# The second pass of a gated cross-attention block: the layer's bias row added to the reloaded x by GpSimd, in place of two TensorE products of ones

## Chip, cores and metric

The kernel runs on one core of a Trainium2 chip. The metric is the device time of one execution in microseconds (us), the median of several runs. Engines: TensorE (PE in the rows), VectorE (DVE), ScalarE (ACT), GpSimd (POOL) and SyncE (SP), whose queue issues all DMA transfers.

## What is computed

The reference, cut to what matters here. The input x is 16 x 256 rows of 256; the two gates are tanh of a scalar.

```python
def _ffn(x, g, be, W1, b1, W2, b2):
    y = _layernorm(x, g, be)
    y = jax.nn.silu(y @ W1 + b1)
    y = y @ W2 + b2
    return y + x
...
xr = _ffn(x, g1, be1, W1a, b1a, W1b, b1b)
y = xr * dcwhz
y = _ffn(y, g2, be2, W2a, b2a, W2b, b2b)
...
x = x + jnp.tanh(g_xattn[0]) * _L0_xattn_ref(ctx_1024, _layernorm(x, axis=-1), ...)
x = x + jnp.tanh(g_ffn[0]) * _L0_ffn_ref(_layernorm(x, axis=-1), ...)
```

dcwhz is a long convolution of the context. The last line is a layer of experts: each token's 8 heads are routed to 2 of 16 small networks each. The change concerns b2b, the bias of the second _ffn's output, 256 numbers, the same for every row of x.

## The kernel before

The 4096 rows are worked on in eight blocks of 512, a block being a tile of 128 partitions x 1024 columns (four groups of 256). The program has no scheduler: each engine runs a stream written out by hand, and semaphores tie them. It has four stretches.

1. To about 184 us: the taps of the convolution, the context, and the **first pass**, the first _ffn over the eight blocks (j = 0 to 7 in `layer1` and `layer2`), with the convolution (`conv`, `flip`) between its parts. The filters come by many loads from `wpd` (L351).
2. About 184 to 300 us: the **second pass**, a loop of eight steps s, with j = 8 + s. A block's result of the first pass, multiplied by the convolution (`gate`), is normalised, turned, multiplied by W2a (`layer1`), put through silu and multiplied by W2b (`layer2`). The result is added to a copy of x that is loaded a second time.
3. From 300 us: the loop over 256 head groups and experts (`up`, `down`, `finish`), to the end.
4. Beside stretch 2, one or two steps behind: the third norm, the heads and the logits of the blocks that are done.

All products are made of three half-precision ones (`THREE`), which is why each value is split into a high and a low half. `layer1_lo` on GpSimd (L1624) makes the low half of the silus, which `layer2` on TensorE waits for (`g_slo`).

In step s of the second pass the engines do this, in this order:

- TensorE: `layer2` of block s-1 (L599, L607), the turn of the third norm of block s-2 (L563), `layer1` of block s (L590), the logits (L693), the heads (L682), the turn of the next gated block. `layer2` begins with two products of a matrix of ones with the bias row (L599), one for each half of PB, that set the bias in all four groups; the 48 products of L607 add to it. Before it TensorE waits for `v_out` and from step 4 on for `v_rd`, which frees PB.
- VectorE: turn's low half (L906), the statistics of block s+1 (`gated_stats`, L923, L930, L936), `norm_shift` (L949, 128x4), steps of the routing of block 0 (`ROUTE0`, L1151 to L1192), `second_out` of block s-1 (L1126), the low half of the third turn, `third_stats`, `second_sum` of block s (L1120), `less_max` (L1137, L1140), `heads_lo` (L1028), `norm_shift` of the third norm.
- ScalarE: the third norm (L1472), in step 5 two exponentials (L1488), the gated norm of block s+1 (L1472), the high half of the third turn (L1441), eight silus (L1449, L1452), the heads' high half (L1466).
- GpSimd: the power -0.5 for the gated norm of block s+1 (`power`, L1618, 128x4), two low halves, the power for the third norm, two low halves, and in steps 0 to 2 the gate of block s+5 (L1634).

The tie between two of them is this. The power waits for VectorE's L936; `norm_shift` waits for the power; the gated norm on ScalarE waits for `norm_shift`. VectorE's queue stands at L949 meanwhile.

The output of the pass is put together on VectorE in two instructions:

```python
def second_sum(b):
    xs = XS[b % 2]
    ve.wait_ge(l_x[1][b % 2], 16 * (b // 2 + 1))
    ve.scalar_tensor_tensor(out=xs, in0=XR[...], scalar=GXS, in1=xs,
                            op0=ALU.mult, op1=ALU.add).then_inc(v_sum, 1)
```

and `second_out`, which adds PB times GXS (tanh of the gate, over 64) to XS. x is loaded into XS by SP (`load_x`, L339) one step ahead, after `second_out` has freed it. `RB` holds a row of 256 numbers in every partition; before the change it is the last layer's bias row, scaled by GpSimd (L1675) and added to the output's rows in the expert loop (`add_row`, L1628).

Of the kernel before, what the change touches and what calls it, by code (L numbers as in the profile page):

```python
# [7 lines left out]
ALU = mybir.AluOpType  # L8
# [5 lines left out]
NB = 8  # L14
# [108 lines left out]
def flamingo_kernel(nc, xd, ctxT, peT, wp1, wp2, win, w1a, w1b, w2a, w2b, wm, wo,  # L123
                    ew1, ew2, eb, cols, rows, ident, ramp, tvec, ones, out):
    with ExitStack() as ctx:

        def sb(name, cols_, dt=F32):
            return ctx.enter_context(nc.sbuf_tensor(name, [128, cols_], dt))

        def sem(name):  # L130
            return ctx.enter_context(nc.semaphore(name))
# [10 lines left out]
        EW1 = sb("EW1", 2048, F16)  # L142
        EW2 = sb("EW2", 512)
        CV = sb("CV", C_N)
        BR = sb("BR", 512, F16)
        RB = sb("RB", 256)
        ON = sb("ON", 512, F16)
        ID = sb("ID", 128)
# [6 lines left out]
        wtd = nc.dram_tensor("wtd", [NB, 128, 512], F32, kind="Internal")  # L155

        RZ = W2["l"][:, 0:1536].bitcast(F32)
        RVS = WK[0:33, 10240:10752]
        G1S, G2S = ([SM[:, 8 + 2 * j + k:9 + 2 * j + k] for k in range(2)] for j in range(2))
        GX, GF, GXS, GFS = SM[:, 2:3], SM[:, 3:4], SM[:, 4:5], SM[:, 5:6]  # L160
        XS = [WK[:, 1024 * i:1024 * i + 1024] for i in range(2)]
# [104 lines left out]
        s_tl = [sem(f"s_tl{b}") for b in range(NB)]  # L266
        s_zx = [sem(f"s_zx{u}") for u in range(4)]
        s_out = [sem(f"s_out{u}") for u in range(2)]
        s_wt = [sem(f"s_wt{b}") for b in range(NB)]
        l_wb = [sem(f"l_wb{i}") for i in range(4)]  # L270

        p_hid, p_tap, p_ctx, p_turn, p_l1, p_l2 = (sem("p_" + n) for n in ("hid", "tap", "ctx", "turn", "l1", "l2"))
# [19 lines left out]
        g_half, g_zero, g_one, g_zpow, g_pow = (sem("g_" + n) for n in ("half", "zero", "one", "zpow", "pow"))  # L292
        g_slo, g_gate = (sem("g_" + n) for n in ("slo", "gate"))
        g_br, g_bo, g_xo, g_ac, g_cm = (sem("g_" + n) for n in ("br", "bo", "xo", "ac", "cm"))

        def pt_freed(kind, i, k):
            return {"turn": (v_lo, 2 * i + k + 1), "conv": (v_dc, NC),
# [37 lines left out]
        def sync_program(sp):  # L335
# [35 lines left out]
            sp.dma_start(ID[:, :], ident).then_inc(l_id, 16)  # L371
            load_context(1)
            sp.dma_start(XR[:, 0:1024], by_part(w1a)).then_inc(l_w1a, 16)
            sp.dma_start(RVS, rows[0:33, 768:1280]).then_inc(l_rv, 16)
            load_context(2)
            load_context(3)
            load_x(0, 1)
# [17 lines left out]
            sp.wait_ge(p_ctx, 4)  # L395
            sp.dma_start(XR[0:98, 6144:8192], ew1).then_inc(l_w2, 16)
            sp.dma_start(EBF, eb).then_inc(l_w2, 16)
            sp.dma_start(RB[:, :], rows[:, 1280:1536]).then_inc(l_bo, 16)

            def swap_context(u):  # L400

# [48 lines left out]

            def keep_weights(b):
                sp.wait_ge(v_wt, b + 1)
                sp.dma_start(wtd.ap()[b, :, :], weighed(b)).then_inc(s_wt[b], 16)

            def spread_weights(m):

                b, g, e = iteration(2 * m)
                if m >= 4:
                    sp.wait_ge(v_mul, 2 * m - 6)
                if e == 0 and g == 0:  # L460
                    sp.wait_ge(s_wt[b], 16)
                for q in range(4):
                    src = bass.AP(tensor=wtd, offset=(128 * b + 32 * q + 16 * g + e) * 512, ap=[[0, 32], [512, 2], [1, 512]])
                    sp.dma_start(WB[m % 4][32 * q:32 * q + 32, :].rearrange("p (e n) -> p e n", e=2), src).then_inc(l_wb[m % 4], 16)

            def store(b, u):
# [2 lines left out]
                sp.dma_start(out[r0:r0 + 256, :].rearrange("(t p) n -> p t n", p=128),  # L469
                             OB[u].rearrange("p (t n) -> p t n", t=2)).then_inc(s_out[u], 16)  # L470

            keep_weights(0)
            for m in range(4):
                if m == 2:
# [22 lines left out]
        def tensor_program(pe):  # L497
# [96 lines left out]
            def layer2(j, w, halfway=None):  # L594

                o = [PB[:, 256 * t:256 * t + 256] for t in range(4)]
                bias = BR[:, 256 * (j // NB):256 * (j // NB) + 256].unsqueeze(1).broadcast_to([128, 2, 256])
                for h in range(2):
                    pe.matmul(PB[:, 512 * h:512 * h + 512].rearrange("p (t n) -> p t n", t=2), ON[:, 0:128], bias,  # L599
                              start=True, stop=False)  # L600
                for k in range(4):
                    if k == 2 and halfway:
                        halfway()
                    pe.wait_ge(g_slo, 4 * j + k + 1)
                    for t in range(4):
                        for a, b in THREE:
                            m = pe.matmul(o[t], S[b][:, 512 * k + 128 * t:512 * k + 128 * t + 128],  # L607
                                          w[a][:, 1024 + 256 * k:1024 + 256 * k + 256],
                                          start=False, stop=(k == 3 and t % 2 == 1 and a + b == THREE[2]))
                m.then_inc(p_l2, 1)  # L610

            def conv(c, s):
# [274 lines left out]
        def vector_program(ve):  # L887
# [228 lines left out]

            def second_sum(b):
                xs = XS[b % 2]
                ve.wait_ge(l_x[1][b % 2], 16 * (b // 2 + 1))
                ve.scalar_tensor_tensor(out=xs, in0=XR[:, 1024 * b:1024 * b + 1024], scalar=GXS, in1=xs,  # L1120
                                        op0=ALU.mult, op1=ALU.add).then_inc(v_sum, 1)

# [490 lines left out]
        def pool_program(po_):  # L1613

            def power(i):
                o, n = 160 + 48 * (i % 3) + 32, 8 if i < NB else 4
                po_.wait_ge(v_ep, i + 1)
                po_.tensor_tensor(SM[:, o:o + n], SM[:, o:o + n], SM[:, 6:7].broadcast_to([128, n]), ALU.pow).then_inc(g_pow, 1)  # L1618

            def layer1_lo(j, tiles=range(4)):  # L1620
                for n in tiles:
                    sh, sl = (S[h][:, 512 * n:512 * n + 512] for h in "hl")
                    po_.wait_ge(a_silu, 4 * j + n + 1)
                    po_.tensor_tensor(sl, SF[n], sh, ALU.subtract).then_inc(g_slo, 1)  # L1624

            def add_row(x):
                x = x.rearrange("p (t n) -> p t n", n=256)
                return po_.tensor_tensor(x, x, RB[:, :].unsqueeze(1).broadcast_to(list(x.shape)), ALU.add)  # L1628

            def gate(b):  # L1630
                xr = XR[:, 1024 * b:1024 * b + 1024]
                po_.wait_ge(v_out, b + 1)
                po_.wait_ge(v_dc, NC)
                po_.tensor_tensor(xr, xr, DC[:, 1024 * b:1024 * b + 1024], ALU.mult).then_inc(g_gate, 1)  # L1634

            po_.memset(ON[:, :], 1.0).then_inc(g_one, 1)
            po_.memset(SM[:, 6:7], -0.5).then_inc(g_half, 1)
            po_.memset(whf, 0.0).then_inc(g_zero, 1)
            po_.memset(BR[:, :], 0.0).then_inc(g_zero, 1)
            po_.wait_ge(g_half, 1)  # L1640
            power(0)
            po_.wait_ge(g_pow, 1)
            po_.wait_ge(a_br, 1)
            po_.tensor_tensor(BR[32:33, :], RVS[32:33, :], BR[32:33, :], ALU.subtract).then_inc(g_br, 1)
            po_.wait_ge(g_br, 1)
            power(1)
            layer1_lo(0)
            power(2)
            po_.wait_ge(v_zep, 1)
            po_.tensor_tensor(zr, zr, SM[:, 6:7].broadcast_to([128, 16]), ALU.pow).then_inc(g_zpow, 1)  # L1650
            for s in range(1, NB - 1):
                layer1_lo(s)
                if s + 2 < NB:
                    power(s + 2)
            layer1_lo(7, range(1))
            power(norm2(0))
            layer1_lo(7, range(1, 4))
            power(norm2(1))
            gate(3)
            gate(4)  # L1660
            for s in range(NB):
                if 1 <= s < NB - 1:
                    power(norm2(s + 1))
                layer1_lo(8 + s, range(2))
                if s >= 1:
                    power(norm3(s - 1))
                layer1_lo(8 + s, range(2, 4))
                if s + 5 < NB:
                    gate(s + 5)
            power(norm3(7))  # L1670
            for n in range(N + 1):
                if n == 2:
                    po_.wait_ge(l_bo, 16)
                    po_.wait_ge(a_tanh, 1)
                    po_.tensor_scalar(RB[:, :], RB[:, :], GF, None, ALU.mult).then_inc(g_bo, 1)  # L1675
                if n < N and n % 32 in (14, 18, 22, 26):
                    b, t = n // 32, (n % 32 - 14) // 4
                    if n == 14:
                        po_.wait_ge(g_bo, 1)
                        po_.wait_ge(a_n3, 7)  # L1680
                    add_row(XR[:, 1024 * b + 256 * t:1024 * b + 256 * t + 256]).then_inc(g_xo, 1)
                if n >= 1:
                    m = n - 1
                    b, g, e = iteration(m)
                    if m == N - 2:
                        break
                    if e:
                        po_.wait_ge(v_mul, m + 1)
                        if e > 1:
                            po_.wait_ge(*summed(m - 1))  # L1690
                        po_.tensor_tensor(AC[g], AC[g], PR[m % 3], ALU.add).then_inc(g_ac, 1)  # L1691
                    elif m:
                        b, g, e = iteration(m - 1)
                        hi, lo = (combined(b, g)[h][:, :] for h in "hl")
                        po_.wait_ge(v_cm, 2 * b + g + 1)
                        po_.tensor_tensor(lo, AC[g], hi, ALU.subtract).then_inc(g_cm, 1)
# [81 lines left out]
```

## Time and profile before

| what | us |
|---|---|
| median of 3 runs | 804.97 |
| lowest and highest | 803.25, 807.3 |
| the profiled execution's own time | 805.38 |
| its span in the trace | 803.6 |
| TensorE busy, of the span | 770.5 (96%) |
| ScalarE busy | 668.9 (83%) |
| VectorE busy | 524.4 (65%) |
| GpSimd busy | 499.3 (62%) |

The profile is of one execution. A busy share is a mean over stretches that are bound by different things, so the second pass has to be looked at by itself. The chain that ended last is followed back from the last instruction to what released it, and tells which engine's delay would have moved the end. An instruction's idle time with its releaser says who was waited for. The granted clock is a share of TensorE's full 2.4 GHz.

### The profile page before, as it was taken

To read this page: it belongs to the slowest core of one execution; us is meant where nothing else is said; L and a number is where in the kernel's file an instruction comes from. 1 tells how busy PE (TensorE), PEld (TensorE's weight loads), DVE (VectorE), ACT (ScalarE), POOL (GpSimd) and SP (SyncE) were. 2 spreads that over 40 slices of the span, in tenths; PEclk is the share of its full clock that TensorE was granted. 3 is DMA by queue.
4 is the path that set the end of the run, shared out by engine and by line. 5 is a ranking of instruction groups with operands and counts; after the bars stand their busy time and mean duration, and the time that the engine had idled before them with its cause. 6 is when DMAs were issued, how large, how long until landed. Compare 5 with 4: busy or idle time off the path is not lost.

```text
span 803.6 us, 23892 instructions
## 1 busy us (share of the span) xinstructions
PE 770.5 (96%) x9972; PEld 396.9 (49%) x9972; DVE 524.4 (65%) x988; ACT 668.9 (83%) x840; POOL 499.3 (62%) x389
## 2 busy tenths in 40 slices
PE   9999789889999998998999999999999999999997
PEld 4667456646676664333343444443444543444533
DVE  5998854557688985684665664664664665664445
ACT  4464854445878878799999999999999999999995
POOL 1374332028764451586788788787787787787674
PEclk9999999989999999999999999999999999999999
DMA  8990599951133316556455555555555555455552
GB/s 285 220 252 30 126 194 189 193 120 34 53 80 89 91 46 161 144 142 164 142 167 150 162 157 161 151 159 165 155 162 149 157 160 165 150 170 148 163 154 67
DMA packets 85971, 117.06 MB, mean 146 GB/s; under 512 B 13123, under 2 KB 65475, under 8 KB 85764
## 3 DMA queue, kind: packets, MB, share of 16 engines
q1 hardware_dynamic: 85864, 115.55, 54.9%
q8 instruction: 78, 1.28, 0.7%
q14 instruction: 29, 0.24, 0.1%
HBM read 101.28 MB, written 6.94 MB: 135 GB/s over the span
## 4 chain that ended last, share of the span: by engine, by line
PE 68%; DVE 10%; ACT 8%; DMA 5%; SPq 4%; issue 3%; POOL 1%; POOLq 0%; DVEq 0%; ACTq 0%
PE PB L801 27%; PE PA L789 18%; PE PT L789 9%; SPq L351 4%; PE PA L590 3%; PE PB L607 3%; DMA RA<-wpd 3%; PE PB L823 2%; DVE WK L906 2%; DVE SM L923 1%; DMA WK<-in_eb 1%; ACT WK L1472 1%; PE PT L682 1%; ACT WK L1452 1%; ACT WK L1596 1%
## 5 line engine op out<-in xcount | busy, mean ns | idle before, releaser
L1691 POOL TENSOR_TENSOR WK<-WK 128x512 f32<-128x512 f32 x238 | 321.9, 1352 | 103.1 <-DVE WK L1342 96.0
L1596 ACT ACTIVATE WK<-PA 128x1024 f32<-128x1024 f32 x349 | 354.2, 1109 | 9.1 <-PE PA L789 9.1
L801 PE MATMUL PB<-WK,EW 128*32 128x512 f32 x2040 | 267.2, 595 | 0.4 <-DVE WK L1342 0.4
L789 PE MATMUL PA<-RA,EW 98*32 98x512 f16 x2800 | 202.8, 380 | 0.8 <-ACT WK L1596 0.8
L1596 ACT ACTIVATE WK<-PT 128x1024 f32<-128x1024 f32 x163 | 181.7, 1115 | 1.2 <-PE PT L789 1.1
L1624 POOL TENSOR_TENSOR WK<-WK 128x512 f16<-128x512 f32 x64 | 79.5, 1254 | 130.1 <-ACT WK L1452 128.8
L789 PEld LDWEIGHTS PA<-RA,EW 98*32 98x32 f16 x2800 | 75.7, 96 | 145.6 <-issue 83.1
L789 PE MATMUL PT<-RA,EW 98*32 98x512 f16 (+1 forms) x1312 | 100.5, 378 | 4.2 <-ACT WK L1596 2.8
L801 PEld LDWEIGHTS PB<-WK,EW 128*32 128x32 f32 x2040 | 66.8, 111 | 47.9 <-DVE WK L1342 0.9
L1342 DVE SCALAR_TENSOR_TENSOR WK<-PB,CV,W2h 128x512 f32<-128x512 f32 x64 | 48.0, 751 | 52.0 <-PE PB L801 52.0
L1342 DVE SCALAR_TENSOR_TENSOR WK<-PB,CV,DC 128x512 f32<-128x512 f32 x64 | 48.0, 751 | 49.4 <-PE PB L801 48.8
L1342 DVE SCALAR_TENSOR_TENSOR WK<-PB,CV,W1h 128x512 f32<-128x512 f32 x64 | 48.0, 750 | 44.1 <-PE PB L801 43.8
L1342 DVE SCALAR_TENSOR_TENSOR WK<-PB,CV,W2l 128x512 f32<-128x512 f32 x63 | 47.3, 750 | 44.3 <-PE PB L801 44.3
L789 PEld LDWEIGHTS PT<-RA,EW 98*32 98x32 f16 x1312 | 36.2, 96 | 71.5 <-issue 38.2
L1449 ACT ACTIVATE WK<-PA,CV 128x512 f16<-128x512 f32 x64 | 44.2, 690 | 24.0 <-PE PA L590 23.4
L1618 POOL TENSOR_TENSOR SM<-SM 128x4 f32<-128x4 f32 (+1 forms) x24 | 33.2, 1385 | 40.4 <-DVE SM L936 22.5
L1452 ACT ACTIVATE WK<-PA,CV 128x512 f32<-128x512 f32 x64 | 44.2, 691 | 0.0
L607 PE MATMUL PB<-W2h,WK 128*128 128x256 f16 x256 | 42.5, 273 | 0.9 <-POOL WK L1624 0.9
L607 PE MATMUL PB<-W1h,WK 128*128 128x256 f16 x256 | 42.6, 273 | 0.5 <-issue 0.5
L590 PE MATMUL PA<-WK,W1h 128*128 128x512 f16 x128 | 38.7, 384 | 0.0
L590 PE MATMUL PA<-WK,W2h 128*128 128x512 f16 x128 | 38.1, 379 | 0.0
L1089 DVE TENSOR_REDUCE DC<-PB 128x256 f32<-128x512 f32 x28 | 19.2, 690 | 28.0 <-PE PB L647 28.0
(220 smaller groups left out, 1081.8 us busy)
## 6 DMA issues: line engine op xcount, KB each, us to landing
RA<-wpd SPq DMA_DIRECT2D x128, 134.1 KB, 5.1
W1h<-wtd SPq DMA_DIRECT2D x128, 128.0 KB, 2.8
DC<-wtd SPq DMA_DIRECT2D x128, 128.0 KB, 2.8
W2h<-wtd SPq DMA_DIRECT2D x128, 128.0 KB, 2.8
W2l<-wtd SPq DMA_DIRECT2D x128, 128.0 KB, 2.7
WK<-in_x SPq DMA_DIRECT2D x15, 512.0 KB, 4.1
RA<-DC SPq DMA_DIRECT2D x96, 64.0 KB, 2.0
out<-WK SPq DMA_DIRECT2D x16, 256.0 KB, 2.8
```

The source lines that it names most:

```text
L351: sp.dma_start(slot(c)[p0:p0 + K1, :, :, :].rearrange("p q i n -> p (q i) n"), src).then_inc(l_T[c % TR], 16)
L590: m = pe.matmul(pa, w[a][:, 512 * k + 128 * n:512 * k + 128 * n + 128], xt[b][:, 512 * k:512 * k + 512], start=(i == 0), stop=(i == 5))
L607: m = pe.matmul(o[t], S[b][:, 512 * k + 128 * t:512 * k + 128 * t + 128], w[a][:, 1024 + 256 * k:1024 + 256 * k + 256], start=False, stop= ...
L789: m = pe.matmul(pre(k)[32 * j:32 * j + 32, w * q:w * q + w], EW1[0:98, 128 * e + 32 * j:128 * e + 32 * j + 32], TS[0:98, h, t0:t0 + w], st ...
L801: m = pe.matmul(o[32 * q:32 * q + 32, :], EW2[:, 32 * e:32 * e + 32], hb[:, 512 * q:512 * q + 512], start=True, stop=True)
L1342: ve.scalar_tensor_tensor(out=dst, in0=po("down", n), scalar=col(C_B2 + e), in1=WB[n // 2 % 4][:, 512 * (n % 2):512 * (n % 2) + 512], op0= ...
L1449: ac.activation(S["h"][:, 512 * n:512 * n + 512], pa, ACT.Silu, scale=1.0 / SC, bias=col(bcol + n))
L1452: ac.activation(SF[n], pa, ACT.Silu, scale=1.0 / SC, bias=col(bcol + n)).then_inc(a_silu, 1)
L1596: ac.activation(HB[n % NH][:, 1024 * p:1024 * p + 1024], pre(k)[:, :], ACT.Gelu, scale=1.0 / (SC * SC)).then_inc(a_gelu, 1)
L1618: po_.tensor_tensor(SM[:, o:o + n], SM[:, o:o + n], SM[:, 6:7].broadcast_to([128, n]), ALU.pow).then_inc(g_pow, 1)
L1624: po_.tensor_tensor(sl, SF[n], sh, ALU.subtract).then_inc(g_slo, 1)
L1691: po_.tensor_tensor(AC[g], AC[g], PR[m % 3], ALU.add).then_inc(g_ac, 1)
```

## The change

In the second pass TensorE's two products with the bias row are left out, and the first of the three products of each half of PB starts the sum. The bias row, times tanh of the gate, is kept in RB from the end of the first pass and added by GpSimd to the whole block of reloaded x, in place, by a new `x_and_bias(b)`. `second_sum` waits for that (`g_xb`) and no longer for the load. On GpSimd, the row is scaled before the first power of the second pass; the addition of block 0 takes the place of gate 4; that of block s comes in step s right after the power of the gated norm of block s+1 (in step 7, where there is no such power, after the low halves of step 6); and the gates 4 to 7 are done at the ends of steps 0 to 3 where gates 5 to 7 were at those of 0 to 2. SP loads the last layer's row into RB only after the eighth addition, ahead of the first block's routing weights. BR is half as wide.

```diff
-        BR = sb("BR", 512, F16)
+        BR = sb("BR", 256, F16)
...
-            sp.dma_start(RVS, rows[0:33, 768:1280]).then_inc(l_rv, 16)
+            sp.dma_start(RVS, rows[0:33, 768:1024]).then_inc(l_rv, 16)
...
-            sp.dma_start(RB[:, :], rows[:, 1280:1536]).then_inc(l_bo, 16)
+            sp.dma_start(RB[:, :], rows[:, 1024:1280]).then_inc(l_bo, 16)
...
+            sp.wait_ge(g_xb, NB)
+            sp.dma_start(RB[:, :], rows[:, 1280:1536]).then_inc(l_bo, 16)
             keep_weights(0)
...
-                bias = BR[:, 256 * (j // NB):256 * (j // NB) + 256].unsqueeze(1).broadcast_to([128, 2, 256])
-                for h in range(2):
+                bias = BR[:, :].unsqueeze(1).broadcast_to([128, 2, 256])
+                for h in range(2 if j < NB else 0):
...
-                                          start=False, stop=(k == 3 and t % 2 == 1 and a + b == THREE[2]))
+                                          start=(j >= NB and k == 0 and t % 2 == 0 and a + b == THREE[0]),
+                                          stop=(k == 3 and t % 2 == 1 and a + b == THREE[2]))
...
             def second_sum(b):
                 xs = XS[b % 2]
-                ve.wait_ge(l_x[1][b % 2], 16 * (b // 2 + 1))
+                ve.wait_ge(g_xb, b + 1)
...
+            def x_and_bias(b):
+
+                if b == 0:
+                    po_.wait_ge(g_bo, 1)
+                po_.wait_ge(l_x[1][b % 2], 16 * (b // 2 + 1))
+                add_row(XS[b % 2]).then_inc(g_xb, 1)
...
             layer1_lo(7, range(1))
+            po_.wait_ge(l_bo, 16)
+            po_.wait_ge(a_tanh, 1)
+            po_.tensor_scalar(RB[:, :], RB[:, :], GX, None, ALU.mult).then_inc(g_bo, 1)
             power(norm2(0))
             layer1_lo(7, range(1, 4))
             power(norm2(1))
             gate(3)
-            gate(4)
+            x_and_bias(0)
             for s in range(NB):
                 if 1 <= s < NB - 1:
                     power(norm2(s + 1))
+                if s:
+                    x_and_bias(s)
                 layer1_lo(8 + s, range(2))
                 if s >= 1:
                     power(norm3(s - 1))
                 layer1_lo(8 + s, range(2, 4))
-                if s + 5 < NB:
-                    gate(s + 5)
+                if s + 4 < NB:
+                    gate(s + 4)
             power(norm3(7))
...
-                    po_.wait_ge(l_bo, 16)
+                    po_.wait_ge(l_bo, 32)
...
-                        po_.wait_ge(g_bo, 1)
+                        po_.wait_ge(g_bo, 2)
```

A further edit puts the eight semaphores `s_wt` into one that counts.

How this stands in GpSimd's stream, from the last powers ahead of the second pass into step 1. SM rows of 128x4 are the powers, XR<-XR,DC the gates, WK<-WK 128x512 the low halves. Before (L1618 power, L1624 low half, L1634 gate):

```order
L1618 TENSOR_TENSOR SM<-SM 128x4 [waits v_ep]
L1624 TENSOR_TENSOR WK<-WK 128x512 [waits a_silu] x3
L1618 TENSOR_TENSOR SM<-SM 128x4 [waits v_ep]
L1634 TENSOR_TENSOR XR<-XR,DC 128x1024 [waits v_dc,v_out] x2
L1624 TENSOR_TENSOR WK<-WK 128x512 [waits a_silu] x4
L1634 TENSOR_TENSOR XR<-XR,DC 128x1024 [waits v_dc,v_out]
L1618 TENSOR_TENSOR SM<-SM 128x4 [waits v_ep]
L1624 TENSOR_TENSOR WK<-WK 128x512 [waits a_silu] x2
L1618 TENSOR_TENSOR SM<-SM 128x4 [waits v_ep]
L1624 TENSOR_TENSOR WK<-WK 128x512 [waits a_silu] x2
L1634 TENSOR_TENSOR XR<-XR,DC 128x1024 [waits v_dc,v_out]
```

And changed (lines stand 4 to 11 further down: L1622 power, L1628 low half, L1645 gate, L1632 the new addition to x, WK<-WK,RB; L1669 the scaling of the row):

```order
L1669 TENSOR_SCALAR RB<-RB,SM 128x256 [waits a_tanh,l_bo]
L1622 TENSOR_TENSOR SM<-SM 128x4 [waits v_ep]
L1628 TENSOR_TENSOR WK<-WK 128x512 [waits a_silu] x3
L1622 TENSOR_TENSOR SM<-SM 128x4 [waits v_ep]
L1645 TENSOR_TENSOR XR<-XR,DC 128x1024 [waits v_dc,v_out]
L1632 TENSOR_TENSOR WK<-WK,RB 128x1024 [waits l_x10,g_bo]
L1628 TENSOR_TENSOR WK<-WK 128x512 [waits a_silu] x4
L1645 TENSOR_TENSOR XR<-XR,DC 128x1024 [waits v_dc,v_out]
L1622 TENSOR_TENSOR SM<-SM 128x4 [waits v_ep]
L1632 TENSOR_TENSOR WK<-WK,RB 128x1024 [waits l_x11]
L1628 TENSOR_TENSOR WK<-WK 128x512 [waits a_silu] x2
L1622 TENSOR_TENSOR SM<-SM 128x4 [waits v_ep]
```

Gate 4 has gone one place back, the addition of block 0 stands where it was, and the addition of block 1 stands between the power of step 1 and that step's first low halves. Steps 2 to 6 have the same pattern.

On TensorE, the start of `layer2` in step 4, behind the turn of the gated block (L563, changed L566). Before:

```order
L563 MATMUL PA<-ID,WK 128x128 [waits a_silu]
L563 MATMUL PA<-ID,WK 128x128 x3
L599 MATMUL PB<-BR,ON 128x512 [waits v_rd,v_out]
L599 MATMUL PB<-BR,ON 128x512
L607 MATMUL PB<-W2h,WK 128x256 [waits g_slo]
L607 MATMUL PB<-W2h,WK 128x256
```

And changed:

```order
L566 MATMUL PA<-ID,WK 128x128 [waits a_silu]
L566 MATMUL PA<-ID,WK 128x128 x3
L610 MATMUL PB<-W2h,WK 128x256 [waits g_slo,v_rd,v_out]
L610 MATMUL PB<-W2h,WK 128x256
L610 MATMUL PB<-W2l,WK 128x256
```

The two rows PB<-BR,ON are gone, and the first product of W2b now carries their waits as well as its own.

On SP's queue, between the spreading of the heads of block 5 (RA<-DC) and the first block's routing weights, in the changed kernel:

```order
L442 DMA RA<-DC 32x2x512 [waits a_hh]
L442 DMA RA<-DC 32x2x512 x7
L474 DMA RB<-in_rows 128x256 [waits g_xb]
L454 DMA wtd<-DC 128x512 [waits v_wt]
L465 DMA W1h<-wtd 32x1024 [waits s_wt]
```

The row RB<-in_rows is new there; the rows around it are as before.

## Rows read from the trace of the kernel before

**Rows 1.** Busy time by stretch: from:to, length, PE, PEld, DVE, ACT, POOL, PEclk, DMA.

```profile
236.00:252.00 16.00, 16.00 (x127) 10.98 (x128) 14.61 (x35) 11.73 (x23) 7.70 (x7) 1.00 0.34 84
```

**Rows 2.** The chain that ended last: start, length, engine, tile, line.

```profile
163.77 5.69 DMA RA<-wpd
...
198.46 0.17 DVE SM L949
...
240.85 1.02 POOL SM L1618
...
241.89 0.03 DVE SM L949
...
256.90 1.03 ACT DC L1488 x2
...
284.14 0.59 PE PB L599 x2
...
299.35 0.69 ACT DC L1466
```

**Rows 3.** Timeline of TensorE: start, length, line, tiles, count [idle before it <- releaser].

```profile
235.99 0.59 PE L599 MATMUL PB<-BR,ON 128*128 128x512 f16 x2 [0.38 <-DVE DC L1140]
...
236.42 0.38 PE L607 MATMUL PB<-W2h,WK 128*128 128x256 f16 x2
```

**Rows 4.** Single lines of GpSimd: count, ns minimum/median/maximum, first and last start.

```profile
L1634 POOL TENSOR_TENSOR XR<-XR,DC x5: 2344/2347/2367, 183.7 to 223.0; 128x1024 f32<-128x1024 f32 x5
...
L1628 POOL TENSOR_TENSOR XR<-XR,RB x32: 722/735/1244, 348.1 to 786.0; 128x256 f32<-128x256 f32 x32
...
L1675 POOL TENSOR_SCALAR RB<-RB,SM x1: 930/930/930, 313.0 to 313.0; 128x256 f32<-128x256 f32 x1
```

**Rows 5.** Timelines of VectorE and GpSimd, around shifts with GpSimd idle.

```profile
226.48 0.16 DVE L949 SCALAR_TENSOR_TENSOR SM<-SM 128x4 f32<-128x4 f32 x1 [1.12 <-POOL SM L1618]
...
231.00 1.16 POOL L1624 TENSOR_TENSOR WK<-WK 128x512 f16<-128x512 f32 x1 [4.55 <-ACT WK L1452]
...
257.72 0.16 DVE L949 SCALAR_TENSOR_TENSOR SM<-SM 128x4 f32<-128x4 f32 x1 [1.12 <-POOL SM L1618]
```

**Rows 6.** SP's timeline, and landing times of loads between 195 and 300 us.

```profile
229.66 0.59 SPq L339 DMA_DIRECT2D WK<-in_x  x1
...
WK<-in_x SPq DMA_DIRECT2D x6, 512.0 KB, 3.8
```

**Rows 7.** Timelines of VectorE and GpSimd where both are at work.

```profile
178.25 1.11 DVE L949 SCALAR_TENSOR_TENSOR SM<-SM 128x4 f32<-128x4 f32 x1 [1.12 <-POOL SM L1618]
...
183.71 2.35 POOL L1634 TENSOR_TENSOR XR<-XR,DC 128x1024 f32<-128x1024 f32 x1
...
184.30 1.77 DVE L949 SCALAR_TENSOR_TENSOR SM<-SM 128x4 f32<-128x4 f32 x1
...
186.00 1.64 DVE L1106 SCALAR_TENSOR_TENSOR XR<-RA,SM,PB 128x256 f32<-128x256 f32 x4
...
186.01 2.36 POOL L1634 TENSOR_TENSOR XR<-XR,DC 128x1024 f32<-128x1024 f32 x1
...
206.13 1.15 POOL L1624 TENSOR_TENSOR WK<-WK 128x512 f16<-128x512 f32 x1
...
206.19 1.11 DVE L949 SCALAR_TENSOR_TENSOR SM<-SM 128x4 f32<-128x4 f32 x1 [3.12 <-POOL SM L1618]
```

**Rows 8.** Timelines of ScalarE, SP and VectorE at the pass's two ends.

```profile
179.65 2.06 ACT L1472 ACTIVATE WK<-XR,SM 128x256 f32<-128x256 f32 x4
...
308.51 0.58 SPq L453 DMA_DIRECT2D wtd<-DC  x1
...
316.03 0.75 DVE L1342 SCALAR_TENSOR_TENSOR WK<-PB,CV,W1h 128x512 f32<-128x512 f32 x1 [4.06 <-PE PB L801]
```

**Rows 9.** TensorE's timeline, and busy times with the clock, after a wait.

```profile
310.09 0.75 PE L682 MATMUL PT<-WK,WMh 128*128 128x512 f16 x2 [1.74 <-DVE WK L906]
...
310.00:313.00 3.00, 2.91 (x8) 1.09 (x9) 1.90 (x10) 2.44 (x3) 0.96 (x1) 0.57 0.41 139
```

More of the change, by code:

```diff
@@ L157, in flamingo_kernel @@
         RZ = W2["l"][:, 0:1536].bitcast(F32)
-        RVS = WK[0:33, 10240:10752]
+        RVS = WK[0:33, 10240:10496]
         G1S, G2S = ([SM[:, 8 + 2 * j + k:9 + 2 * j + k] for k in range(2)] for j in range(2))
@@ L268, in flamingo_kernel @@
         s_out = [sem(f"s_out{u}") for u in range(2)]
-        s_wt = [sem(f"s_wt{b}") for b in range(NB)]
+        s_wt = sem("s_wt")
         l_wb = [sem(f"l_wb{i}") for i in range(4)]
@@ L294, in flamingo_kernel @@
         g_br, g_bo, g_xo, g_ac, g_cm = (sem("g_" + n) for n in ("br", "bo", "xo", "ac", "cm"))
+        g_xb = sem("g_xb")
         def pt_freed(kind, i, k):
@@ L452, in keep_weights @@
                 sp.wait_ge(v_wt, b + 1)
-                sp.dma_start(wtd.ap()[b, :, :], weighed(b)).then_inc(s_wt[b], 16)
+                sp.dma_start(wtd.ap()[b, :, :], weighed(b)).then_inc(s_wt, 16)
             def spread_weights(m):
@@ L460, in spread_weights @@
                 if e == 0 and g == 0:
-                    sp.wait_ge(s_wt[b], 16)
+                    sp.wait_ge(s_wt, 16 * (b + 1))
                 for q in range(4):
```

## The prediction

> **What bounds the kernel now.** The page's chain of waits gives 68% of the span to TensorE, nearly all in the expert loop (L801, L789) after 315 us, which the change leaves alone. The second pass, 184 to 300 us, is what matters. By busy time of stretches TensorE is full there: 16.00 of 16 us in the step from 236 us, with VectorE at 14.61 [rows 1]. That suggests that every product removed is time won. The chain in order of time says otherwise [rows 2]. In the steps from 197 to 283 us it runs VectorE (statistics, L936), GpSimd (the power, L1618), VectorE (the shift, L949), then ScalarE's norm (L1472) or on along VectorE: at 198.46, 241.89 and four more times with the same pieces. TensorE is on it only from 284.14 us, when the last full step's products start, to 299.35, where ScalarE takes over. A gap shows the same: before the bias product at 235.99 TensorE had waited 0.38 us for VectorE [rows 3]. TensorE is nearly as long as the chain, but is not the chain.
>
> **The products removed.** Two products per block, eight blocks. From the start of a pair to that of the next product is 236.42 - 235.99 = 0.43 us [rows 3], so 8 x 0.43 = 3.4 us leave TensorE. In steps 1 to 6 the freed time becomes a longer wait for VectorE or GpSimd, which arrive no earlier: zero. At 284.14 the pair is on the chain [rows 2]: -0.43. The pair of the eighth block lies beside ScalarE's third norms and gelus: zero. The first pass keeps its products; the narrower copies of the bias lie at its start, and the chain there is that of the filter loads, the last of which lands at 169.46 [rows 2]: zero.
>
> **The addition itself.** x_and_bias reads two SBUF operands, 128x1024. The nearest row is the gate, same engine, operation and size: 2.35 us; the 256-column row addition takes 0.73, and four of them 2.9 [rows 4]. I take 2.35. GpSimd has room: between the power at 225.44 and its next work at 231.00 it idles 4.55 us [rows 5], and the reloaded x is there: that of block 4 is issued at 229.66, takes 3.8 us at the median and is wanted only after the power of 240.85 [rows 2, 6]. VectorE asks for the sum last in its step. So counted by engine time alone the addition is free. The cost is in where it starts.
>
> **What stands behind the power.** The addition is the instruction right after the power. GpSimd starts its next instruction 0.04 us before the power's recorded end, VectorE's shift comes 0.02 us after it. Where GpSimd already had an instruction there, the trace shows what happens [rows 7]: at 206.13 a 1.15 us subtraction starts, at 206.19 the shift of four columns, and the shift takes 1.11 us instead of 0.16, up to the subtraction's end. At 178.25 the same, 1.11. At 184.30 the shift meets the gate of 183.71 and takes 1.77 us, up to that gate's end at 186.06. With GpSimd idle it takes 0.16 [rows 5]. So an addition of 2.35 us that wins the start by 0.06 us holds the shift until it ends: power's end - 0.04 + 2.35 + 0.02 = 2.33 us after the power, against 0.19 before. That is **2.14 us later**, in each step in which a power of a gated norm is followed by the addition: x_and_bias 1 to 6, six steps. Behind the shift on VectorE wait the route steps and second_out, and on ScalarE the gated norm of 2.08 us and all activations queued after it. Each of the six shifts is on the chain or within 0.1 us of it (in the step from 252 us ScalarE's exponentials end at 257.93, the shift at 257.88 [rows 2, 5]), so each delay goes through whole: 6 x 2.14 = **12.8 us**. second_out itself (L1126) has one operand in PSUM; VectorE's four first_out instructions, of that kind too, began with a gate at 186.0 and were done at 187.64, 0.7 us before it [rows 7], so I charge it nothing.
>
> The Trainium skill speaks against this change (SBUF — State Buffer, "Who interferes with whom"): a VectorE instruction with two SBUF inputs and a GpSimd instruction that reads SBUF exclude each other, and the one that issues first holds the port for its whole length. The shifts of rows 7 agree with it. By a mere sharing of bandwidth each shift would lose at most its own 0.16 us again, and the six would cost 1.0 instead of 12.8. The skill also says (Perfetto Trace Analysis, "GPSIMD Engine Instruction") that a GpSimd span is unreliable and start-to-start spacing is to be used: from 183.71 to 186.01 that is 2.30 for a gate, and the six would give 12.5. Nothing below uses this.
>
> **The rest.** x_and_bias(0) takes the place of gate 4, same length, and VectorE waits for it as for that gate: zero. Addition 7 runs after 285.8 us, with no power before it; it can hold a route step (L1184, at 287.6) by 0.5 us while VectorE has 0.3 to spare and TensorE leads: zero. Gate 7 now ends step 3 of GpSimd: 237.6 + 2.35 = 239.95, and the power waits until 240.85 anyway: zero. Scaling the row in front of the first power (0.93 us by the later one [rows 4]) is different: the shift of 178.25 waited for the first power, ScalarE's gated norm at 179.65 came 0.3 us after the shift's end, and the following powers and gates queue behind: between 0 and 0.93, I take **+0.8** [rows 7, 8]. The second load of the row goes on SP's queue ahead of the store of the weights at 308.51 and makes the spreads about 0.6 us later (an issue there takes 0.58); the first instruction to use them had waited 4.06 us for TensorE's product, until 316.03 [rows 8]: zero, at most 0.6.
>
> **Sum**, against the profiled execution's 805.38: 12.8 + 0.8 - 0.4 = +13.2, 818.6. The median of the three runs is 0.4 lower than that execution, so I say **818.2 us**, 1.6% slower. What this measurement can tell from no change is about 0.5%, 4.0 us: the bounds are 800.9 and 809.0.
>
> **Rivals.**
> - *The shift gets in first.* If waiting for the load's semaphore delays the addition's start by more than 0.06 us, the shift takes 0.16 us and the addition fills the idle 4.55 us. Then +0.8 - 0.4: 805.4, no change. For it: the race is close, and a load's semaphore in that place is in no row. Against: the subtraction of rows 7 also waits for a semaphore that is long set, and was ahead both times. Where the shift wins only some of the six, each win takes 2.1 off 818.2.
> - *TensorE is the bound.* If the products are on the path in all eight blocks and nothing is held, 3.4 us go: 801.6, faster, at the edge of what can be told. For it: 16.00 of 16 us busy. Against: the wait of rows 3 and the chain. It decides only if the shifts are not held and VectorE, 14.61 of 16 busy plus 1.12 of waiting for the power, could follow; that leaves VectorE 0.3 us.
> - *The clock.* TensorE will now wait about 2.5 us in each step, in one or two pieces. After its wait of 1.74 us that ended at 310.09 the granted clock was 0.57 over 310 to 313 us [rows 9], mostly its lower level of 1.2 GHz. Such a fall costs it 3 x 0.43 = 1.3 us of work, some 1.5 with its last part. A step would be 18 us long for 15.5 of work, so falls in steps 1 to 6 are hidden; one in front of the products of 284.14 is on the path: up to +1.5, 819.7, and with late spreads 820.3.
> - *The load is late.* Then GpSimd stands in front of the low halves that TensorE needs. It has 8 us in hand (229.66 + 3.8 = 233.5 against 241.8) [rows 2, 6]; no row speaks for it.
>
> **How the numbers follow.** The shift held in all or nearly all six steps, with or without falls of the clock: 0.84, from 811 (half the holds at full price, 6.4 + 0.8 - 0.4 = 6.8, gives 811.8) to 821.5. The shift first: 0.11. TensorE the bound: 0.04, of which half beyond 0.5%. A late load or another stall above 821.5: 0.01. The range 811.0 to 821.5 leaves out the middle two and some of the edges. Faster by over 0.5%: 0.03. Within: 0.12. Slower: 0.85.
>
> **What would show it.** In the changed profile the shift after each power of a gated norm should take about 2.3 us in six steps, beside an addition of 2.35 us with a start 0.06 us before it. Steps should be 18 us apart instead of 16, VectorE's other work unchanged, TensorE's idle time in the second pass up by some 16 us (12.8 + 3.4), the expert loop just moved. The prediction is wrong if the shifts read 0.16 us, if they read 2.3 and the steps still start 16 us apart, or if the expert loop's length changes.

## The result, and the profile after

The changed kernel takes 818.06 us at the median (815.27 to 822.88, 6 runs) against 804.2 for the kernel before (802.53 to 808.26, 6 runs): 1.0183 times as long, with a 95% interval of 1.015 to 1.0217. The prediction was 818.2, within 811.0 to 821.5. The profiled execution took 820.48 us, its span is 818.7 against 803.6.

Lines of kernel.py are 3 to 16 further down in the changed kernel: the shift is L953 (before L949), the power L1622 (L1618), the gate L1645 (L1634), second_out L1130 (L1126), the products of W2b L610 (L607). The addition has the line of `add_row`, L1632.

The page's chain of waits, by engine and line. TensorE's part falls from 68% to 64%, and VectorE's shift, which had no line of its own before, is there with 2%:

```profile
PE 64%; DVE 10%; issue 8%; ACT 6%; SPq 6%; DMA 4%; POOL 2%; POOLq 0%; DVEq 0%; ACTq 0%
PE PB L805 26%; PE PA L793 18%; PE PT L793 9%; SPq L352 4%; PE PB L610 3%; PE PB L827 2%; PE PA L593 2%; DVE SM L953 2%; DVE WK L910 2%; PE PT L686 2%; DMA WK<-in_eb 1%; ACT WK L1476 1%; ACT WK L1456 1%; DVE SM L927 1%; DMA wpd<-RA 1%
```

The second pass in one stretch of each kernel, from the first product with W2b in `layer2` of the last first-pass block (the one behind the two products of ones) to the first expert product that reads a gelu (178.72 to 314.92 before, 180.88 to 330.28 after). Columns as in [rows 1]; first before, then after:

```profile
178.72:314.92 136.20, 132.65 (x1010) 88.82 (x1012) 106.55 (x239) 104.68 (x182) 75.40 (x56) 0.99 0.27 72
```

```profile
180.88:330.28 149.40, 132.59 (x993) 87.92 (x995) 120.78 (x239) 104.61 (x182) 94.95 (x65) 0.98 0.24 65
```

136.20 us became 149.40: **+13.2**. TensorE was busy for the same 132.6 us in it, though it had 3.4 us less to do (a fall of its clock and the way busy time is counted, below), and stood idle 16.8 us instead of 3.6. VectorE's busy time rose by 14.2 us though its instructions are the same in number (239): that is time in which an instruction was issued and held. GpSimd's rose by 19.5, of which the eight additions of 2.35 are 18.8; each window has one scaling of a row, and the new one lies just ahead of it, at 179.24. The rest of the profiled difference lies outside: the first pass ended 2.2 us later, with its filter loads, and this start of the second pass lies between 175.7 and 182.8 us in the profiles of this study without order between the kernels; the expert loop was 0.3 us shorter.

The six shifts behind the powers of gated norms, on VectorE's timeline (start, length, what it waited for). They answer to the 0.16 us of [rows 5]:

```profile
201.45 2.30 DVE L953 SCALAR_TENSOR_TENSOR SM<-SM 128x4 f32<-128x4 f32 x1 [1.13 <-POOL SM L1622]
...
217.00 2.30 DVE L953 SCALAR_TENSOR_TENSOR SM<-SM 128x4 f32<-128x4 f32 x1 [1.12 <-POOL SM L1622]
...
233.78 2.30 DVE L953 SCALAR_TENSOR_TENSOR SM<-SM 128x4 f32<-128x4 f32 x1 [1.12 <-POOL SM L1622]
...
251.36 2.31 DVE L953 SCALAR_TENSOR_TENSOR SM<-SM 128x4 f32<-128x4 f32 x1 [1.12 <-POOL SM L1622]
...
269.33 2.31 DVE L953 SCALAR_TENSOR_TENSOR SM<-SM 128x4 f32<-128x4 f32 x1 [1.12 <-POOL SM L1622]
...
288.17 2.31 DVE L953 SCALAR_TENSOR_TENSOR SM<-SM 128x4 f32<-128x4 f32 x1 [1.12 <-POOL SM L1622]
```

And GpSimd's power and addition beside the fourth of them:

```profile
250.32 1.01 POOL L1622 TENSOR_TENSOR SM<-SM 128x4 f32<-128x4 f32 x1 [0.91 <-DVE SM L940]
251.29 2.36 POOL L1632 TENSOR_TENSOR WK<-WK,RB 128x1024 f32<-128x1024 f32 x1
```

The addition starts at 251.29, 0.04 us before the power's end at 251.33; the shift is issued at 251.36 and ends at 253.67, 0.02 after the addition. The powers started at 197.42, 210.83, 225.44, 240.85, 256.68 and 273.36 us before and at 200.40, 215.96, 232.74, 250.32, 268.29 and 287.13 now. From one to the next the delay grows by 2.15, 2.17, 2.17, 2.14 and 2.16.

TensorE's waits from the heads of step 3 to the logits of step 4, three of them where [rows 3] had one:

```profile
240.11 0.60 PE L686 MATMUL PT<-WK,WMh 128*128 128x512 f16 x2 [1.12 <-DVE WK L910]
...
245.40 0.38 PE L610 MATMUL PB<-W2h,WK 128*128 128x256 f16 x2 [1.65 <-issue]
...
257.69 0.23 PE L697 MATMUL PB<-EBh,DC 128*128 128x64 f16 x2 [0.84 <-DVE XR L1130]
```

It waits for the third turn's low half, then, where the bias product had been, 1.65 us for what frees PB (the profile names no releaser; VectorE's L1144, which reads PB last, ends at 245.29), and then for second_out in front of the logits.

### The profile page after: what moved, and what is told of

It is laid out like the page before. It is cut to its first block, busy times and chain, and to the rows that moved or that the text cites. A ratio compares the mean times of both kernels' runs of the same rounds, so it can differ in the third digit from the quotient of the medians.

```text
span 818.7 us, 23875 instructions
## 1 busy us (share of the span) xinstructions
PE 771.3 (94%) x9956; PEld 388.3 (47%) x9956; DVE 538.2 (66%) x988; ACT 668.5 (82%) x840; POOL 518.3 (63%) x398
## 4 chain that ended last, share of the span: by engine, by line
PE 64%; DVE 10%; issue 8%; ACT 6%; SPq 6%; DMA 4%; POOL 2%; POOLq 0%; DVEq 0%; ACTq 0%
PE PB L805 26%; PE PA L793 18%; PE PT L793 9%; SPq L352 4%; PE PB L610 3%; PE PB L827 2%; PE PA L593 2%; DVE SM L953 2%; DVE WK L910 2%; PE PT L686 2%; DMA WK<-in_eb 1%; ACT WK L1476 1%; ACT WK L1456 1%; DVE SM L927 1%; DMA wpd<-RA 1%
## 5 line engine op out<-in xcount | busy, mean ns | idle before, releaser
L1628 POOL TENSOR_TENSOR WK<-WK 128x512 f16<-128x512 f32 x64 | 78.6, 1241 | 128.5 <-ACT WK L1456 127.2
L793 PEld LDWEIGHTS PA<-RA,EW 98*32 98x32 f16 x2800 | 72.3, 96 | 148.7 <-issue 92.9
L805 PEld LDWEIGHTS PB<-WK,EW 128*32 128x32 f32 x2040 | 63.8, 111 | 50.9 <-DVE WK L1346 0.9
L793 PEld LDWEIGHTS PT<-RA,EW 98*32 98x32 f16 x1312 | 34.5, 95 | 73.0 <-issue 43.3
L1622 POOL TENSOR_TENSOR SM<-SM 128x4 f32<-128x4 f32 (+1 forms) x24 | 34.4, 1433 | 39.0 <-DVE SM L940 20.0
L610 PE MATMUL PB<-W2h,WK 128*128 128x256 f16 x256 | 44.0, 279 | 7.9 <-issue 5.1
L610 PE MATMUL PB<-W1h,WK 128*128 128x256 f16 x256 | 42.5, 273 | 1.2 <-issue 1.2
L1476 ACT ACTIVATE WK<-XR,SM 128x256 f32<-128x256 f32 x32 | 16.6, 590 | 31.2 <-DVE SM L953 31.2
L1093 DVE TENSOR_REDUCE DC<-PB 128x256 f32<-128x512 f32 x28 | 19.2, 691 | 29.6 <-PE PB L651 29.6
```

The source lines that it names most:

```text
L793: m = pe.matmul(pre(k)[32 * j:32 * j + 32, w * q:w * q + w], EW1[0:98, 128 * e + 32 * j:128 * e + 32 * j + 32], TS[0:98, h, t0:t0 + w], st ...
L805: m = pe.matmul(o[32 * q:32 * q + 32, :], EW2[:, 32 * e:32 * e + 32], hb[:, 512 * q:512 * q + 512], start=True, stop=True)
```

## Experiments

Theories at the start. **Port**: an addition that starts between the power and the shift holds the shift, and this makes nearly all of the loss. **GpSimd's time**: 2.35 us more of work in each step makes something late, wherever it stands. **TensorE**: the removed products, the moved gates, or falls of its clock matter. Besides the times I use one length of the profile that leaves out the two parts which vary by themselves (the first pass, and the stretch at 300 us, below): from the first product with W2b in `layer2` of the last first-pass block to the start of VectorE's last shift of the pass. It is read from one profile of each kernel. The fourth column is the part of the difference that has arisen when the first of the six shifts starts (19.74 us into the length before).

| kernel | this length, us | against before | of it ahead of the six shifts | median, us | ratio to before, 95% |
|---|---|---|---|---|---|
| before | 119.38 | | | | |
| changed | 132.85 | +13.5 | +0.8 | 818.06 | 1.0183 (1.015 to 1.0217) |
| e1 addition after shift | 123.01 | +3.6 | +1.8 | 806.51 | 1.0041 (1.0013 to 1.007) |
| e2 no additions | 119.48 | +0.1 | +0.6 | 805.2 | 1.0016 (0.9988 to 1.0044) |
| e3 two halves | 128.18 | +8.8 | +1.7 | 812.19 | 1.0107 (1.0055 to 1.0158) |
| e4 four quarters | 124.80 | +5.4 | +1.7 | 808.02 | 1.0044 (1.0019 to 1.0069) |
| e5 products out | 119.04 | -0.3 | +0.1 | 804.3 | 1.0 (0.9975 to 1.0024) |
| e6 placed | 118.47 | -0.9 | +0.1 | 803.68 | 0.999 (0.9972 to 1.0007) |
| e7 placed, free | 119.18 | -0.2 | +0.5 | 803.97 | 0.9985 (0.9963 to 1.0008) |
| e8 before, free | 120.15 | +0.8 | +0.5 | 803.88 | 0.9993 (0.9974 to 1.0013) |
| e9 memset | 119.76 | +0.4 | +0.7 | 805.45 | 1.0024 (0.9992 to 1.0055) |
| e10 ones kept | 133.10 | +13.7 | +0.8 | 817.46 | 1.0187 (1.0142 to 1.0233) |

Medians of the kernel before beside them: 804.7 (e1 to e4), 804.31 (e5 to e8), 803.94 (e9, e10).

The fourth column varies between 0.6 and 1.8 us among programs whose streams do not differ yet in that place (changed, e1 to e4, e9, e10). The rows show a tie there. One of VectorE's own gates (L1119, two SBUF inputs) and a low half of GpSimd (L1628) start at the same time to 0.01 us. In the changed kernel the gate took 1.21 us and the low half 2.22. In e1, and so in e3 and e4, it is the gate that takes long, and VectorE is late from there on:

```profile
184.20 2.25 DVE L1119 TENSOR_TENSOR XR<-XR,DC 128x1024 f32<-128x1024 f32 x1
```

```profile
184.21 1.16 POOL L1628 TENSOR_TENSOR WK<-WK 128x512 f16<-128x512 f32 x1
```

### The addition waits for the shift (e1)

```diff
                 if 1 <= s < NB - 1:
                     power(norm2(s + 1))
+                    po_.wait_ge(v_nb, norm2(s + 1) - 7)
                 if s:
                     x_and_bias(s)
```

> The changed kernel, with one wait more: additions 1 to 6 start only when VectorE's shift behind the same power is done. The addition is as long as before and stays in the same idle stretch of GpSimd. If the hold of the shift by the addition is the cause (2.14 us in each of six steps), the six shifts read about 0.16 us and 12.8 us go; in steps 4 and 6 the addition then runs into routing instructions with two SBUF inputs and holds them instead, about 1.6 and 1.9 us. Together 818.1 - 12.8 + 3.5 = 808.8 us. If the extra 2.35 us of GpSimd work per step or a late load of x is the cause, nothing is won: 818.

Measured: 806.51, ratio 1.0041. The same additions, six of them started 0.28 us after the power's end and not 0.04 us before it, and some 11 us are back (9.8 by the length). In step 3, VectorE and GpSimd (start, length):

```profile
232.37 0.16 DVE L953 SCALAR_TENSOR_TENSOR SM<-SM 128x4 f32<-128x4 f32 x1 [1.12 <-POOL SM L1622]
232.46 1.28 DVE L1130 SCALAR_TENSOR_TENSOR XR<-PB,SM,WK 128x1024 f32<-128x1024 f32 x1
```

```profile
232.61 2.35 POOL L1632 TENSOR_TENSOR WK<-WK,RB 128x1024 f32<-128x1024 f32 x1 [0.28 <-DVE SM L953]
```

The shift takes 0.16 us. second_out, issued 0.15 us before the addition, and the addition both take their usual time. In step 5 the addition is first by 0.43 us, and second_out is not held either:

```profile
265.20 2.36 POOL L1632 TENSOR_TENSOR WK<-WK,RB 128x1024 f32<-128x1024 f32 x1 [0.28 <-DVE SM L953]
```

```profile
265.63 1.27 DVE L1130 SCALAR_TENSOR_TENSOR XR<-PB,SM,WK 128x1024 f32<-128x1024 f32 x1
```

It has one operand in PSUM. This pair of rows was missing before. In steps 4 and 6 the addition holds a routing instruction with two SBUF inputs instead, which takes 0.69 us by itself:

```profile
249.32 2.02 DVE L1161 TENSOR_TENSOR W1l<-W1l,SM 128x512 f32<-128x512 f32 x1
...
281.31 2.47 DVE L1173 TENSOR_TENSOR W1l<-W1l,SM 128x512 f32<-128x512 f32 x1
```

1.33 and 1.8 us are lost there. With the row's 0.8 and the products' -0.4 that would be 3.5 of the 3.6 in the table, but the agreement is chance. By the starts of the shifts the 3.6 are 1.8 ahead of the first of them (the tie above), 1.33 in step 4, -1.0 in step 5, where the shift of the third norm takes 0.15 us in place of 1.16, and 1.5 behind the last (1.8 for the held instruction, -0.3 for the products). GpSimd's total time as the cause falls.

### No additions (e2)

Blocks 1 to 7 get no bias of the second layer here.

```diff
-            sp.wait_ge(g_xb, NB)
+            sp.wait_ge(g_xb, 1)
...
             def second_sum(b):
                 xs = XS[b % 2]
-                ve.wait_ge(g_xb, b + 1)
+                ve.wait_ge(l_x[1][b % 2], 16 * (b // 2 + 1))
+                if b == 0:
+                    ve.wait_ge(g_xb, 1)
...
-                if s:
-                    x_and_bias(s)
```

> The changed kernel without additions 1 to 7 (their blocks get no bias, VectorE's sum waits for the load itself); the products of ones stay out, the scaling of the row, addition 0 and the moved gates stay in. Held shifts as the cause: 818.1 - 12.8 = 805.3 us. If the removed products or the moved gates cost the time, 818.

Measured: 805.2, ratio 1.0016. The removed products, the moved gates and the scaling together make 0.1 us by the length, +0.6 ahead of the six shifts and -0.5 from there on, where the sum had +0.8 and -0.4. The loss is in the additions.

### The addition in two and in four instructions (e3, e4)

```diff
-                add_row(XS[b % 2]).then_inc(g_xb, 1)
+                w = 1024 // 2
+                for i in range(2):
+                    m = add_row(XS[b % 2][:, w * i:w * i + w])
+                m.then_inc(g_xb, 1)
```

e4 has `1024 // 4` and `range(4)`.

> The changed kernel with each addition in two instructions of 128x512. If an instruction of GpSimd holds the shift for its own length, the shift is let in after the first half (1.3 us): 1.07 us in place of 2.14 in steps 1, 2, 3 and 5; in steps 4 and 6 the second half also meets a routing instruction, about 2.2 and 1.5. Sum 8.0 in place of 12.8: 813.3 us. If the shift waits for all of GpSimd's work ahead of the next wait, or the loss goes with the engine's total time, 818 or a little more.

> The same in four instructions of 128x256, 0.70 us from start to start. Held by one instruction only: 0.5 us in steps 1, 2, 3 and 5, about 1.5 and 1.0 in steps 4 and 6, sum 4.5: 809.8 us, though GpSimd works longer (2.9 us for 2.35). With GpSimd's total time as the cause it would be slower than with two halves: 820.

Measured: 812.19 and 808.02. In step 3, the piece and the shift of e3:

```profile
229.46 1.27 POOL L1632 TENSOR_TENSOR WK<-WK,RB 128x512 f32<-128x512 f32 x1
```

```profile
229.52 1.22 DVE L953 SCALAR_TENSOR_TENSOR SM<-SM 128x4 f32<-128x4 f32 x1 [1.12 <-POOL SM L1622]
```

and of e4:

```profile
227.48 0.72 POOL L1632 TENSOR_TENSOR WK<-WK,RB 128x256 f32<-128x256 f32 x1
```

```profile
227.55 0.68 DVE L953 SCALAR_TENSOR_TENSOR SM<-SM 128x4 f32<-128x4 f32 x1 [1.12 <-POOL SM L1622]
```

The shift is 2.30 or 2.31, 1.22 or 1.23 and 0.68 us long behind a piece of 2.35, 1.27 and 0.72, all six times each. A hold lasts one instruction; the waiting engine gets in before the next. More GpSimd work (2.8 us for 2.35) in smaller pieces is faster. For the routing instructions of steps 4 and 6 I had charged too much in all: they and the pieces take turns. In e3 the one in step 4 took 0.93 and that in step 6 1.24 us, 0.24 and 0.55 over their usual length, where about 1.1 and 0.4 were charged; in e4 1.07 and 0.69, 0.38 and nothing over it, where 1.0 and 0.5 were.

### Products out of the kernel before (e5), products kept in the changed one (e10)

```diff
-                for h in range(2):
+                for h in range(2 if j < NB else 0):
...
-                                          start=False, stop=(...))
+                                          start=(j >= NB and k == 0 and t % 2 == 0 and a + b == THREE[0]), stop=(...))
```

> The kernel before with only the products of ones left out in the second pass (the second layer's bias is missing from the output). If TensorE is on the path only in the last full step: 804.2 - 0.4 = 803.8 us, no change. If TensorE is the bound of the pass, as its busy share there says: 804.2 - 3.4 = 800.8.

Measured: 804.3, ratio 1.0 (0.9975 to 1.0024), which leaves out a gain of 3.4 us (0.9958). By the length 0.3 us. Where the products stood TensorE now waits in three of the steps:

```profile
233.87 0.38 PE L607 MATMUL PB<-W2h,WK 128*128 128x256 f16 x2 [0.77 <-issue]
...
249.69 0.27 PE L607 MATMUL PB<-W2h,WK 128*128 128x256 f16 x1 [0.21 <-issue]
...
282.01 0.38 PE L607 MATMUL PB<-W2h,WK 128*128 128x256 f16 x2 [0.85 <-issue]
```

The wait at 235.99 of [rows 3], 0.38, is the 0.77 of 233.87 here: the products removed are found again as a wait.

e10 is the other way round: the changed kernel with `for h in range(2)` and `start=False` again (the row added is the first layer's, since BR no longer holds the other).

> The changed kernel with the two products of ones back in layer2 of the second pass (with the first layer's row, since the second's is no longer there, so the output has a wrong bias too many). The additions stay. TensorE then waits for VectorE in each step, so the products cost only the 0.43 us of the last full step: 818.1 + 0.4 = 818.5 us. If TensorE's length matters beside the held shifts: up to 821.5.

Measured: 817.46, ratio 1.0187 against the changed kernel's 1.0183; the length is 0.25 us more. With or without the additions TensorE's sixteen products cost next to nothing.

### A memset in the addition's place (e9)

Blocks 1 to 6 get no bias here.

```diff
-                if s:
-                    x_and_bias(s)
+                if 1 <= s < NB - 1:
+                    po_.wait_ge(l_x[1][s % 2], 16 * (s // 2 + 1))
+                    po_.memset(SMX, 0.0).then_inc(g_xb, 1)
+                if s == NB - 1:
+                    x_and_bias(s)
```

> The changed kernel with additions 1 to 6 replaced by a memset of 128x1024 into a free tile: GpSimd writes and reads nothing (those blocks get no bias). It starts where the addition did and should last 0.95 us (1.15 us for 128x1264 at the start of the program). If a hold needs both engines to read, the six shifts read 0.16 us, 12.8 us go and the time is 805.3. If any GpSimd instruction holds the shift for its own length, the shifts read 0.9 us and the time is 805.3 + 6 x 0.75 = 809.8.

Measured: 805.45. In step 3, GpSimd and VectorE:

```profile
224.02 0.95 POOL L1680 MEMSET WK<- 128x1024 f32 x1
```

```profile
224.10 0.16 DVE L953 SCALAR_TENSOR_TENSOR SM<-SM 128x4 f32<-128x4 f32 x1 [1.12 <-POOL SM L1622]
```

The memset is issued 0.08 us before the shift and lasts 0.95 us; the shift takes 0.16 beside it, here and in the other steps. This instruction, which only writes, does not hold it. The same kernel has the subtraction behind the first third norm's power, which reads, and the shift there takes 1.11 us as in the kernel before. The section "Who interferes with whom" of SBUF — State Buffer, in the Trainium skill, says that a VectorE instruction with two SBUF inputs contends with a GpSimd instruction that reads SBUF and not with one that only writes it; the six shifts of 0.16 us beside a memset agree.

### Everything kept, placed elsewhere (e6)

```diff
+            po_.wait_ge(l_bo, 16)
+            po_.wait_ge(a_tanh, 1)
+            po_.tensor_scalar(RB[:, :], RB[:, :], GX, None, ALU.mult).then_inc(g_bo, 1)
             layer1_lo(7, range(1))
...
-                if s:
+                if s in (1, 2, 3, 5):
+                    po_.wait_ge(v_nb, norm2(s + 1) - 7)
                     x_and_bias(s)
...
                 layer1_lo(8 + s, range(2, 4))
-                if s + 4 < NB:
-                    gate(s + 4)
+                if s in (3, 5, 6):
+                    x_and_bias(s + 1)
+                if s in (0, 1, 2, 4):
+                    gate({0: 4, 1: 5, 2: 6, 4: 7}[s])
```

> The changed kernel with every addition kept but placed where it holds nothing: the row is scaled ahead of the first low half, while GpSimd idles; additions 1, 2, 3 and 5 wait for the shift; additions 4, 6 and 7 stand at the ends of steps 3, 5 and 6; gate 7 at the end of step 4. Held shifts and the scaling as the cause: 818.1 - 12.8 - 0.8 = 804.5 us, the same as before. Cost by GpSimd's total time: 817 or more.

Measured: 803.68, ratio 0.999 (0.9972 to 1.0007). All of the loss is gone with all of the work still done. GpSimd at the end of step 3, where addition 4 now lies in front of a power that waits anyway:

```profile
237.53 2.35 POOL L1632 TENSOR_TENSOR WK<-WK,RB 128x1024 f32<-128x1024 f32 x1
240.79 1.02 POOL L1622 TENSOR_TENSOR SM<-SM 128x4 f32<-128x4 f32 x1 [0.91 <-DVE SM L940]
```

It is not measurably faster than the kernel before. By the length it gains 0.9 us: 0.3 behind the last of the six shifts, where the pair of products of the last full step stood, and 0.8 in step 5, where the shift of the third norm takes 0.15 us and not 1.16.

### Two holds of the kernel before taken away (e7, e8)

```diff
+            po_.wait_ge(v_nb, 2)
             gate(3)
...
                     power(norm3(s - 1))
+                if s == 1:
+                    po_.wait_ge(v_nb, norm3(0) - 7)
```

> The kernel above, and two more holds that stand in the kernel before taken away: gate 3 waits for the second shift (held 1.6 us at 184.30), and the third low half of step 1 waits for the first shift of a third norm (held 0.95 us at 206.19). Both are on the chain: 804.5 - 2.5 = 802.0 us. If other work takes their place: 804.5.

> The kernel before with only those two waits added. 804.2 - 2.5 = 801.7 us if both holds are on the chain; 804.2 if not.

Measured: 803.97 (0.9985) and 803.88 (0.9993): nothing won, a miss. Both holds are gone; the second shift of e8 and what GpSimd and VectorE then do:

```profile
181.35 0.15 DVE L949 SCALAR_TENSOR_TENSOR SM<-SM 128x4 f32<-128x4 f32 x1
...
184.15 3.19 DVE L1115 TENSOR_TENSOR XR<-XR,DC 128x1024 f32<-128x1024 f32 x1
```

```profile
181.59 4.67 POOL L1634 TENSOR_TENSOR XR<-XR,DC 128x1024 f32<-128x1024 f32 x2 [0.79 <-DVE SM L949]
186.22 6.47 POOL L1624 TENSOR_TENSOR WK<-WK 128x512 f16<-128x512 f32 x4
192.65 2.34 POOL L1634 TENSOR_TENSOR XR<-XR,DC 128x1024 f32<-128x1024 f32 x1
```

The shift takes 0.15 us where [rows 7] had 1.77. But gate 3 begins 0.79 us later for it, the two gates hold VectorE's own gate (L1115) for 3.19 us in all (1.89 before), the four low halves start at 186.22, and they take 6.47 us (5.54 before). Gate 5 and the power behind it are then late: counted from `layer2`'s first product with W2b the power starts after 19.2 us (194.95 - 175.78) where it was 18.7 (197.42 - 178.72). In this stretch GpSimd's queue is next on the chain, so a wait on it gives back what the shift wins. The second hold fared no better: with the shift of the third norm at 0.16 us in place of 1.11, the next two shifts of gated norms started 13.71 us apart (195.99 and 209.70) where it was 13.41.

## Why the prediction was right

- *TensorE is not the chain.* Right: e5 and e10. Its 16.00 of 16 us busy hid a slack as large as the products: what was taken out became a wait. The pair on the chain was counted at 0.43 us, e5 shows 0.3 by the length (0.5 from the first of the six shifts on).
- *The addition fits in GpSimd's idle time, at 2.35 us.* Right: 2.35 in all eight. x was there each time.
- *The shift is held for the addition's length, 2.14 us in six steps, 12.8 in all.* Right in mechanism and size: shifts of 2.30 or 2.31, 2.14 to 2.17 more from each to the next, 1.86 behind the sixth, where the products' 0.3 is off, and e1, e3, e4, e6 and e9 show that it is the order of starts, the length of one instruction and the reading that count.
- *The scaling in front of the first power, +0.8.* Right for the changed kernel, within a range of 0.6 to 1.8 us. Counted from `layer2`'s first product with W2b the second shift ended after 8.15 us (189.03 - 180.88) where it was 7.35 (186.07 - 178.72), and with the scaling ahead of the low half (e6) after 7.41. With the same streams up to there it was 7.9 in e2 and 8.0 in e9, and 9.1 in e1 and e3, where the tie went the other way. That the changed profile met the 0.8 is in part luck.
- *second_out not charged.* Right, by e1's rows of step 5.
- *The clock.* It fell once in the pass, after TensorE's wait of 2.27 us in front of `layer2` of step 1, and the 48 products took 7.07 us instead of 5.4, 1.7 more where the prediction had 1.5. The next shifts were no later for it: 15.55 us apart, 13.41 before plus 2.14. e10, with a wait of 1.76 us there and no fall, has them 15.56 apart. No fall came in front of the products of the last full step: the +1.5 of that rival did not come.
- *TensorE's idle time up by 16 us.* Too high: 13.3, where 12.8 + 3.4 is 16.2. The fall accounts for 1.7 of the difference of 2.9. The rest is about what the counting of busy time makes: a product of 256 columns is shown as 0.27 us long though the next can start 0.11 us after it, so each wait behind one is shown some 0.16 us short. The changed kernel shows 15 waits in this stretch and the kernel before 6, which makes 1.4 us, an estimate.
- *The rivals.* The shift did not get in first in any of the six. The load was not late.

That the sum of 13.2 and the pass's growth of 13.2 agree to the tenth is partly luck: the medians' ratio has an interval of 5 us. So is the hit of 818.2 on 818.06: the median of the kernel before went from 804.97 with 3 runs to 804.2 with 6, and by the medians the growth is 13.9 us.

## What to carry to other kernels

Before work is moved to GpSimd into an idle stretch, look at what VectorE issues at the start of that stretch. If it is an instruction with two SBUF inputs and GpSimd's reads too, the later one waits for the whole of the other, and a four-column instruction on the chain can lose 2.1 us to a 1024-column one that nobody is waiting for. Let the short one go first with a wait on its semaphore, or cut the long one, and then see whose queue is next on the chain, since the wait is paid there.

## What was not expected

TensorE's clock did not follow the wait in front of it. Ahead of the heads of block 6 TensorE is idle for 1.74 us in three of the twelve profiles (before, e8, e10) and for 2.17 in the other nine. Before, its granted clock over the 3 us behind the wait was 0.57 ([rows 9]), and the stretch from VectorE's last shift to the first expert product that reads a gelu took 16.8 us (298.10 to 314.92). In e8 the same wait of 1.74 us was followed by the full clock, 1.00, and the stretch took 15.1. The longer wait of 2.17 us was followed by the full clock as well in e3 and e4, and by the lower one in the changed kernel (0.50). TensorE's rows there, of before and then of e8; the products of the second row of each take 1.06 us in the one and 0.59 in the other:

```profile
310.09 0.75 PE L682 MATMUL PT<-WK,WMh 128*128 128x512 f16 x2 [1.74 <-DVE WK L906]
...
312.34 1.06 PE L682 MATMUL PT<-WK,WMh 128*128 128x512 f16 x2
```

```profile
307.93 0.60 PE L682 MATMUL PT<-WK,WMh 128*128 128x512 f16 x2 [1.74 <-DVE WK L906]
...
309.23 0.59 PE L682 MATMUL PT<-WK,WMh 128*128 128x512 f16 x2
```

In the twelve profiles this stretch is 16.5 to 16.8 us long eight times and 14.8 to 15.1 four times, and the changed kernel with 16.55 belongs to the first. The fall costs 1.7 us and comes and goes between executions whose work there is the same. What decides it was not tried.
